# Two more chunks of gate and up weights decoded in phase A of a fused adaLN and NF4 feed-forward kernel, with phase A reordered

## The diff under test

Phase A takes 24 gate and up units and two down units instead of 20 and two; the ring of stationaries grows from 10 to 12 chunks, and `wt` shrinks from two buffers to one. Ten of the 16 tiles now turn two units. In phase A, the adapter matmuls of the unit left over from the tile before move ahead of the turning of the rows, and the tile's own unit is turned earlier or later against `ffn_z` as shown. The setup decodes 8 passes ahead instead of 12, and each tile 13 instead of 10 or 11. In phase B the units are dealt out anew, each is decoded 0.8 instead of 0.5 slots ahead of its turn, and the adapter matmuls stand before the last chunk of `down` instead of in its middle.

```diff
-    ST = 10
+    ST = 12
...
-    UNITS = [(kind, c) for c in range(10) for kind in "gu"]
+    UNITS = [(kind, c) for c in range(12) for kind in "gu"]
...
-        [("d", 3), ("d", 4), ("d", 5), ("d", 6), ("g", 10), ("u", 10)],
-        [("d", 7), ("g", 11), ("d", 8), ("u", 11), ("d", 9), ("d", 10), ("g", 12), ("u", 12), ("g", 13)],
-        [("d", 11), ("u", 13), ("d", 12), ("g", 14), ("d", 13), ("u", 14), ("d", 14), ("g", 15), ("u", 15), ("g", 16)],
-        [("d", 15), ("u", 16), ("d", 16), ("g", 17), ("d", 17), ("u", 17), ("g", 18), ("u", 18), ("d", 18)],
-        [("d", 19), ("g", 19), ("d", 20), ("u", 19), ("d", TAIL), ("g", 20), ("u", 20), ("t", TAIL)],
+        [("d", 3), ("d", 4), ("d", 5), ("d", 6), ("g", 12), ("u", 12), ("g", 13)],
+        [("d", 7), ("u", 13), ("d", 8), ("g", 14), ("d", 9), ("u", 14), ("d", 10), ("g", 15)],
+        [("d", 11), ("u", 15), ("d", 12), ("g", 16), ("d", 13), ("u", 16), ("d", 14), ("g", 17)],
+        [("d", 15), ("u", 17), ("d", 16), ("g", 18), ("d", 17), ("u", 18), ("d", 18), ("g", 19)],
+        [("d", 19), ("u", 19), ("d", 20), ("g", 20), ("d", TAIL), ("u", 20), ("t", TAIL)],
...
         PLACE_A[t, 0] = len(PLACE_A)
-        if t % 3 == 0:
+        if 5 * t % 8 < 5:
             PLACE_A[t, 1] = len(PLACE_A)
...
-    STEPS_SETUP = 12
-    STEPS_A = [11 if t < 12 else 10 for t in range(NT)]
+    STEPS_SETUP = 8
+    STEPS_A = [13] * NT
...
-    AHEAD = 0.5
+    AHEAD = 0.8
...
-        wt = sb("wt", [P, 2, DC, P], F32)
+        wt = sb("wt", [P, DC, P], F32)
...
+        def left_over(t):
+            return PLACE_A.get((t, 1), PLACE_A.get((t, 0)))
...
@@ ScalarE, copy of a turned unit
-                wait(act, ga_mm, m - 1)
-                act.activation(wt[:, m % 2, :, :], ps_t[:, :].rearrange("p (q i) -> p q i", q=DC), ACT.Copy
+                wait(act, ga_mm, m)
+                act.activation(wt[:, :, :], ps_t[:, :].rearrange("p (q i) -> p q i", q=DC), ACT.Copy
...
@@ ScalarE, a tile of phase A
-                some_lines(at, 3)
+                if (t - 1, 1) in PLACE_A:
+                    evac_unit(PLACE_A[t - 1, 1])
+                some_lines(at, 2)
+                if is_gu(left):
+                    evac_ga(left)
+                some_lines(at + 2, 3)
                 if t > 0:
                     evac_x1t(t - 1)
-                some_lines(at + 3, 4)
-                if b_before is not None and UNITS[b_before][0] != "d":
-                    evac_ga(b_before)
-                evac_unit(a)
-                some_lines(at + 7, 2)
+                some_lines(at + 5, 4)
                 if t + 1 < NT:
                     evac_y(t + 1, 0)
+                evac_unit(a)
                 some_lines(at + 9, STEPS_A[t] - 9)
                 at += STEPS_A[t]
-                if UNITS[a][0] != "d":
+                if b is not None and is_gu(a):
                     evac_ga(a)
-                if b is not None:
-                    evac_unit(b)
...
@@ VectorE, a tile of phase A
-                some_steps(at, 4)
+                some_steps(at, 5)
                 sum_x1(t, 0)
-                some_steps(at + 4, 4)
-                if UNITS[a][0] == "d":
-                    low_wd(a)
-                some_steps(at + 8, 1)
+                some_steps(at + 5, 4)
                 if t + 1 < NT:
                     low_y(t + 1, 0)
                 some_steps(at + 9, 1)
+                if UNITS[a][0] == "d":
+                    low_wd(a)
...
@@ TensorE, a tile of phase A
                 ffn_z(t, 0, 0)
+                if is_gu(left):
+                    adapter_ga(left)
+                ffn_z(t, 0, 1)
                 if t > 0:
                     turn_x1(t - 1, a)
-                ffn_z(t, 0, 1)
                 if t + 1 < NT:
                     cond_y(t + 1)
-                if b_before is not None and UNITS[b_before][0] != "d":
-                    adapter_ga(b_before)
+                ffn_z(t, 1, 0)
                 turn_unit(a, t)
-                ffn_z(t, 1, 0)
                 if t > 0:
                     adapter_bx(t - 1)
...
-                if UNITS[a][0] != "d":
+                ffn_z(t, 1, 1)
+                if b is not None and is_gu(a):
                     adapter_ga(a)
-                ffn_z(t, 1, 1)
                 if b is not None:
                     turn_unit(b, t)
...
@@ TensorE, a slot of phase B
-                    down(g, t, range(chunks // 2))
+                    down(g, t, range(chunks - 1))
                     if before is not None and UNITS[before][0] != "d":
                         adapter_ga(before)
-                    down(g, t, range(chunks // 2, chunks))
+                    down(g, t, range(chunks - 1, chunks))
```

More of the change, by code:

```diff
@@ L172, in adaln_ffn @@
         w_stage = [sb("w_stage0", [P, DC, P], F32, setup)] + w_late
+        lbq = sb("lbq", [P, DC, P], F32, setup)
         setup.close()
@@ L196, in adaln_ffn @@
         phase_a.close()
-        lb = wt[:, 0, :, :].rearrange("p (n q) r -> p n (q r)", n=NAD)
-        lbq = wt[:, 1, :, :]
+        lb = wt.rearrange("p (n q) r -> p n (q r)", n=NAD)
         lbt = xs[:, XS - 1, :]
@@ L296, in adaln_ffn, with is_gu @@
         WD_HI, WD_LO = (wd_early_hi, wd_late_hi), (wd_early_lo, wd_late_lo)
+        def is_gu(n):
+            return n is not None and UNITS[n][0] != "d"
+        def left_over(t):
+            return PLACE_A.get((t, 1), PLACE_A.get((t, 0)))
         def chunk_no(g, b, k):
@@ L461, in split_bx @@
                 pool.tensor_tensor(lo, bx_f[:, :], hi.bitcast(F32), ALU.subtract).then_inc(bx_split, 1)
-            def is_gu(n):
-                return n is not None and UNITS[n][0] != "d"
             pool.wait_ge(ids_in, 16)
@@ L477, in _ @@
                     store_x1(t - 1)
-                if t > 0 and is_gu(PLACE_A.get((t - 1, 1))):
-                    split_ga(PLACE_A[t - 1, 1])
+                if is_gu(left_over(t - 1)):
+                    split_ga(left_over(t - 1))
                 if t > 0:
                     split_bx(t - 1)
-                if is_gu(PLACE_A[t, 0]):
+                if (t, 1) in PLACE_A and is_gu(PLACE_A[t, 0]):
                     split_ga(PLACE_A[t, 0])
@@ L589, in _ @@
             for jc in range(DC):
-                some_lines(at, 2 if jc < 4 else 1)
-                at += 2 if jc < 4 else 1
+                some_lines(at, 1)
+                at += 1
                 evac_w(jc)
@@ L604, in _ @@
             for t in range(NT):
-                a, b, b_before = PLACE_A[t, 0], PLACE_A.get((t, 1)), PLACE_A.get((t - 1, 1))
+                a, b, left = PLACE_A[t, 0], PLACE_A.get((t, 1)), left_over(t - 1)
                 if t > 0:
                     evac_y(t, 1)
-                some_lines(at, 3)
+                if (t - 1, 1) in PLACE_A:
[4 more added lines that the diff above has]
+                some_lines(at + 2, 3)
                 if t > 0:
                     evac_x1t(t - 1)
-                some_lines(at + 3, 4)
-                if b_before is not None and UNITS[b_before][0] != "d":
-                    evac_ga(b_before)
-                evac_unit(a)
-                some_lines(at + 7, 2)
+                some_lines(at + 5, 4)
                 if t + 1 < NT:
                     evac_y(t + 1, 0)
+                evac_unit(a)
                 some_lines(at + 9, STEPS_A[t] - 9)
                 at += STEPS_A[t]
-                if UNITS[a][0] != "d":
+                if b is not None and is_gu(a):
                     evac_ga(a)
-                if b is not None:
-                    evac_unit(b)
             def silu(g, b, k):
@@ L645, in _ @@
             act.wait_ge(z_mm, 4 * NT)
+            if (NT - 1, 1) in PLACE_A:
+                evac_unit(PLACE_A[NT - 1, 1])
             silu(0, 0, 0)
@@ L765, in _ @@
             dve.wait_ge(lw_ready, 2)
-            dve.tensor_copy(lbq.rearrange("p q (n r) -> p q n r", n=NAD),
+            dve.tensor_copy(lbq[:, :, :].rearrange("p q (n r) -> p q n r", n=NAD),
                             lb.rearrange("p n (q r) -> p q n r", q=DC)).then_inc(lb_scaled, 1)
-            some_steps(0, 2)
-            at = 2
+            at = 0
             for jc in range(DC):
-                some_steps(at, 2 if jc < 2 else 1)
-                at += 2 if jc < 2 else 1
+                some_steps(at, 1)
+                at += 1
                 low_w(jc)
@@ L927, in adapter_ga @@
                 for q in range(DC):
-                    ins = pe.matmul(ga_bank(n), ad_at[:, q, :, :].rearrange("p n r -> p (n r)"), wt[:, m % 2, q, :],
+                    ins = pe.matmul(ga_bank(n), ad_at[:, q, :, :].rearrange("p n r -> p (n r)"), wt[:, q, :],
                                     start=q == 0, stop=q == DC - 1)
```

## The computation

```python
# layer 0: a 64x64 matrix per sample, then a dense layer with LoRA
y  = einsum('bct,bcd->bdt', x, cond_weights[id0])
x1 = x + (y @ W.T + bias + sum_n (y @ A_n.T) @ (B_n * 2 * lora_weights[n]).T)
# layer 1: an adapter of rank 16 per sample, then a gated FFN of 2752 hidden units with 4-bit weights
Bx = einsum('bni,bri->bnr', x1, B[id1]);  c = einsum('bnr,bor->bno', Bx, A[id1])
Wg, Wu, Wd = (NF4[codes] * scales, one scale per 64 codes)     # gate, up: 2752x1024; down: 1024x2752
out = x1 + (silu(c @ Wg.T) * (c @ Wu.T)) @ Wd.T
```

## Where the time went without the edit

| | before |
|---|---|
| median of 3 runs | 1100.68 us (1100.24 to 1100.74) |
| profiled execution, its own time | 1100.7 us |
| span of the profile | 1099.0 us |
| TensorE (PE) busy | 1026.5 us, 93% |
| VectorE (DVE) busy | 813.6 us, 74% |
| ScalarE (ACT) busy | 806.4 us, 73% |
| GpSimd (POOL) busy | 213.1 us, 19% |
| the chain that ended last, by engine | PE 54%, DVE 24%, ACT 10%, issue 9% |

### Its profile

The page is one execution under the profiler, slowest core; times in us unless marked ns, Lnnn a source line. Parts: engine busy times, 40 slices in busy tenths (PEclk is TensorE's granted clock), DMA queues, the critical chain, the costliest instruction groups (busy, mean ns, idle before and its releaser), DMA issues.

```text
span 1099.0 us, 14511 instructions
## 1 busy us (share of the span) xinstructions
PE 1026.5 (93%) x5352; PEld 861.5 (78%) x5352; DVE 813.6 (74%) x815; ACT 806.4 (73%) x961; POOL 213.1 (19%) x285
## 2 busy tenths in 40 slices
PE   4899999999999889899999999999989999899995
PEld 3588888988888767778778778787878877788884
DVE  4778887878787788778888888888887788871220
ACT  4767777776677788878888888888888888863341
POOL 4003223232221111111111111121111211122111
PEclk9899999999999998999999999999999999999998
DMA  9735444464342366565645446455554645534667
GB/s 245 220 96 137 102 124 116 109 154 110 85 98 58 58 115 111 100 115 96 115 82 92 96 96 115 97 95 96 102 100 87 116 80 103 106 58 68 107 114 115
DMA packets 62950, 117.89 MB, mean 107 GB/s; under 512 B 6272, under 2 KB 38544, under 8 KB 62880
## 3 DMA queue, kind: packets, MB, share of 16 engines
q0 software_dynamic: 17504, 59.80, 34.7%
q1 hardware_dynamic: 44048, 56.11, 17.7%
q10 hardware_dynamic: 1328, 1.05, 0.3%
HBM read 58.22 MB, written 67.11 MB: 114 GB/s over the span
## 4 chain that ended last, share of the span: by engine, by line
PE 54%; DVE 24%; ACT 10%; issue 9%; SPq 2%; DMA 1%; DVEq 0%; POOL 0%; ACTq 0%
DVE val L692 12%; PE ps_z L1009 12%; PE ps_y L1009 11%; PE ps_z L886 10%; PE ps_gu L991 6%; DVE val L694 5%; ACT ring L525 5%; PE ps_t L928 3%; PE ps_t L920 3%; PE ps_gu L928 3%; ACT inter L629 2%; PE ps_y L875 2%; PE ps_gu L903 2%; DVE val L711 1%; DVE wd_late_lo L736 1%
## 5 line engine op out<-in xcount | busy, mean ns | idle before, releaser
L525 ACT ACTIVATE ring<-codes 128x1024 f32<-128x1024 int32 x455 | 455.4, 1053 | 119.2 <-DVE val L692 114.5
L692 DVE TENSOR_TENSOR val<-val,ring 128x1024 f32<-128x1024 f32 x260 | 318.1, 1223 | 15.2 <-issue 0.2
L694 DVE SCALAR_TENSOR_TENSOR val<-ring,val 128x1024 f32<-128x1024 f32 x195 | 238.0, 1220 | 11.1 <-ACT ring L525 2.5
L819 DVE TENSOR_TENSOR inter<-ps_gu,inter 128x512 f32<-128x512 f32 x88 | 60.7, 690 | 149.6 <-ACT inter L629 149.6
L497 POOL DMA_DIRECT2D out<-staged x96 | 82.6, 860 | 379.0 <-ACT staged L643 375.1
L886 PE MATMUL ps_z<-we_hi,y_hi 128*128 128x512 f32 x256 | 105.5, 412 | 3.6 <-DVE y_lo L744 3.6
L886 PE MATMUL ps_z<-we_hi,y_lo 128*128 128x512 f32 x256 | 101.1, 395 | 0.0
L886 PE MATMUL ps_z<-we_lo,y_hi 128*128 128x512 f32 x256 | 100.9, 394 | 0.0
L629 ACT ACTIVATE inter<-ps_gu 128x512 f32<-128x512 f32 x88 | 51.7, 587 | 62.9 <-PE ps_gu L991 62.3
L920 PE MATMUL ps_t<-ident,val 128*128 128x128 f32 x520 | 70.9, 280 | 20.0 <-DVE val L711 19.1
L1009 PE MATMUL ps_y<-wd_late_hi,in_hi 128*128 128x512 f32 x256 | 82.1, 402 | 6.9 <-DVE in_lo L825 5.5
(11 more groups left out here) (117 smaller groups left out, 1829.8 us busy)
## 6 DMA issues: line engine op xcount, KB each, us to landing
out<-staged POOLq DMA_DIRECT2D x96, 512.0 KB, 5.3
codes<-in_L_ffn_gate_codes SPq DMA_DIRECT2D x21, 512.0 KB, 3.5
codes<-in_L_ffn_up_codes SPq DMA_DIRECT2D x21, 512.0 KB, 3.7
codes<-in_L_ffn_down_codes SPq DMA_DIRECT2D x21, 512.0 KB, 4.0
xs<-in_x SPq DMA_DIRECT2D x16, 512.0 KB, 3.6
out<-in_L_ffn_bias SPq DMA_DIRECT2D x4, 2048.0 KB, 13.2
out<-xs POOLq DMA_DIRECT2D x16, 512.0 KB, 5.5
w_stage<-in_L_ffn_W SPq DMA_DIRECT2D x8, 512.0 KB, 9.9
```

The lines of the kernel that those rows point to most:

```text
L525: act.activation(ring[:, (k - 1) % RING, :], codes[:, n % 2, :], ACT.Identity, bias=offset, scale=slope).then_inc(lines, 1)
L692: ins = dve.tensor_tensor(v, v, line, pick)
L694: ins = dve.scalar_tensor_tensor(out=v, in0=line, scalar=add, in1=v, op0=ALU.add, op1=pick)
L819: dve.tensor_tensor(inter[:, q % 2, :], ps_u[:, :], inter[:, q % 2, :], ALU.mult).then_inc(inter_ready, 1)
```

## Measured

Change in run time: -1.5%.

The changed kernel takes 1083.2 us (median of 4 runs, 1082.8 to 1084.9) against 1100.7 us; the ratio is 0.9846 with a 95% interval of 0.983 to 0.9861, 17.5 us less.

The account below looks back on a forecast made before the run. The prediction took TensorE to bound every stage, with VectorE's decode causing its waits in phase B. Its sum: 1100.7 + 3.5 (phase A) + 2 (first group) - 1.5 (setup) - 16.5 (middle groups) = about 1088 us, range 1077 to 1098.

Parts of the forecast that it names:

- Its reason for phase B: Middle groups of phase B: lighter VectorE load, earlier decode, later adapter matmuls take back about 16.5 of 23 us of waits.
- the rival's mechanism: Phase A turns VectorE-bound: the decode has no lead left; late units hold the single buffer and TensorE's queue.
- 3.5 us of new waits: Phase A: VectorE at about 92% still fits under TensorE's 315 us, with less slack; 3 to 4 us of waits.
- The strongest way to the other side: Phase A VectorE-bound, one more microsecond per tile over 16 tiles, fuller first group: 1106 us; slower by over 0.2%: 0.10.
- Its other half: Phase A: every late unit holds the single buffer of turned weights and TensorE's in-order queue; no size of its own.
- The setup: Before phase A: decoding four passes less ahead may save 1 to 2 us, entered as 1.5 in the sum.
- The first group: First group of phase B: seven units for six, no relief, may add 2 us.

## Afterwards

### Why the prediction was right, and where its terms were wrong

**The main cause.** The kernel became 17.5 us faster because its four middle groups of phase B stopped waiting for the decode of the 4-bit weights. They had 36 units to decode and now have 31. The stage fell from 537.3 to 492.7 us: 13.0 us is TensorE work that went elsewhere, and 31.6 us is delay that vanished: 20.4 us of TensorE's idle time and 11.2 us in which it was busy but slow. Load explains most of that delay: in the kernel before, with about a sixth of the columns left out of VectorE's merging passes in these groups, they took 524.8 us, and with ScalarE's lines cut as well 511.1 us. So 26 of the 32 us come back by lightening the two engines' decode alone, 12.5 with VectorE and 13.7 more with ScalarE. That cut was a little smaller than the change's (40 of 46 us of VectorE time, 32 of 42 of ScalarE's). Decoding 0.8 instead of 0.5 slots ahead and moving the adapter matmuls behind more of `down` give 2.6 us (with both put back the groups took 495.3 us); about 3 us of the 32 are not told apart. ScalarE's lines were not cut alone, so its share without VectorE's is not known.

**The direction and the size: right.** The prediction said 1088 us within 1077 to 1098, faster with a chance of 0.84. It was 1083.2.

**Its reason for phase B: right, but sized at half.** It took back 16.5 of the 23 us of waits that the trace names in the middle groups. The runs show 31.6 us net of moved work. Two things failed in that term. Nearly all of the waits went: TensorE's idle time there fell from 23.5 to 3.1 us. And waits cost more than the idle time that they are booked with: TensorE's busy time fell by 24.2 us, 11 more than the moved work. About 5 of the 11 us are the clock, by an estimate from the trace: in the kernel before it was at its lower level, 1.2 GHz, for 10.2 us of these groups, just after stops of TensorE, and matmuls took nearly twice as long from one to the next there (427 against 227 ns); in the changed kernel it stayed at 2.4 GHz. Of the other 6, about 3 are the matmul before each stop, by another estimate (22 stops before, 5 after): it is booked as busy for about 389 ns, past its step of 227. What is left no run tells apart. The step counted idle time where it should have compared the stage with its TensorE work alone.

**Phase A: the rival's mechanism was real, and its size was missed.** The prediction gave phase A 3.5 us of new waits, because VectorE's 289 us would fit under TensorE's 315. Net of the moved work it lost 18.4 us. With only half the columns merged in phase A's 26 units, and everything else as changed, that stage took 312.5 us instead of 337.9: VectorE's passes cost 25.4 us there, although VectorE was busy only 298 of 338 us. The strongest way to the other side had named this: phase A held by VectorE, at about a microsecond per tile more. It came true at 1.15 us per tile (18.4 over 16), and the kernel was still faster, since the middle groups gave twice what was booked. Its other half, that the single buffer holds things up, is not what the trace shows: in phase A no wait is listed for ScalarE's copies into that buffer. What failed is the reading of busy shares as slack. VectorE and ScalarE wait for each other through a ring of five lines and in-order queues. In phase A of the changed kernel ScalarE's copy of `y` stands behind lines that wait for VectorE, VectorE's next pass stands behind that copy, and TensorE waits behind both; at 88% busy there was no slack left.

The Trainium skill, Perfetto Trace Analysis, section "Identifying the Most-Contended Engine", ranks VectorE, ScalarE and GpSimd by occupancy, but TensorE by its matmul work against the peak and by the busy share of its weight loads, not by its matmul busy time; the first of these two no trace here gives. The prediction set VectorE's 289 us against 315 us of matmul busy time. TensorE's weight loads in phase A were 268.5 us before and 279 after, less than VectorE's 289. In the stages that the runs changed, the traces agree with that ranking; "idle" is TensorE's:

| stage | VectorE | ScalarE | weight loads | idle, us |
|---|---|---|---|---|
| phase A, before | 81% | 71% | 87% | 4.7 |
| phase A, after | 88% | 77% | 83% | 19.7 |
| phase A, after, with half the merging | 66% | 83% | 89% | 0.7 |
| middle groups, before | 80% | 81% | 79% | 23.5 |
| middle groups, before, with VectorE's passes cut | 74% | 83% | 81% | 15.3 |
| middle groups, before, with ScalarE's lines cut too | 76% | 79% | 83% | 6.1 |
| middle groups, after | 78% | 80% | 84% | 3.1 |

TensorE idles little where its weight loads rank first. The same page, section "Identifying Performance Opportunities", tells to improve the most-contended engine; this agrees, since with VectorE's passes cut ScalarE ranked first, and cutting its lines gave 13.7 us more. The margins are small (80, 81 and 79% in the middle groups before), so the ranking supports the chain of waits and does not replace it.

**An untold gain inside phase A.** With the units left as before but the new order and the single buffer kept, phase A took 302.1 us against 309.1. So the 28.8 us by which it grew are 7.0 us gained, 10.4 us of TensorE work and 25.4 us of decode. The prediction had expected the one buffer to cost waits; at the old load it did not.

**The setup and the first group.** The setup was to save 1 to 2 us and saved 1.8. The first group was to lose 2 us beyond its extra unit's work and lost nothing (0.7 us less). TensorE idled there as long as before (11.9 and 11.6 us), but the clock was at its lower level for 3.4 us instead of 10.2.

**How the errors met.** Phase A came out 14.9 us worse than forecast and the middle groups 15.1 us better. The total was near by luck, because these two cancel, and not because the terms were known.

### What to carry to other kernels

Where two engines decode for a third through a short ring, moving work from a stage that waits to one that doesn't pays twice in the first (the waits, and the slower matmuls after them) and may cost in the second before its engines read 100% busy: here at 88%. Take the size from the stage's length less the bounding engine's own work, and from the chain of waits; and set the other engines' busy time against TensorE's weight loads rather than its matmul busy time. A schedule tuned for one load can be wrong for another: with the old dealing of units the middle groups took 14.7 us longer under the earlier decode and the later adapter matmuls (the single buffer came with them, but copies into it did not wait for it), and with the new dealing the same two edits gained 2.6 us. When forecasting a sum of large opposite terms, size each stage for itself, since a right total proves little.

### What the hardware showed that was not expected

GpSimd's small operations became slow when they started beside certain VectorE passes. The 128x128 subtraction that makes the low half of a stationary (`st_lo`) had a median of 462 ns in phase A before, and 1319 ns after. What decides is the pass that VectorE runs as the subtraction starts. Two of them, in the kernel after:

```profile
110.49 0.69 DVE L751 TENSOR_TENSOR y_lo<-ps_y,y_hi 128x512 fp32r<-128x512 f32 x1 [1.78 <-ACT y_hi L576]
110.53 0.46 POOL L446 TENSOR_TENSOR st_lo<-ga_f,st_hi 128x128 fp32r<-128x128 f32 x1
...
112.83 3.93 DVE L701 SCALAR_TENSOR_TENSOR val<-ring,val 128x1024 f32<-128x1024 f32 x3
...
115.75 1.33 POOL L446 TENSOR_TENSOR st_lo<-ga_f,st_hi 128x128 fp32r<-128x128 f32 x1
```

The first starts beside a pass that reads one of its inputs from PSUM (`ps_y`) and takes 0.46 us. The second starts in a decode pass, whose inputs both lie in SBUF, and ends 0.32 us after that pass. So it is with all 23 of them in phase A after: 14 start in a decode pass and take 1318 to 1336 ns, nine start beside a pass that reads PSUM and take 454 to 467. Before, 3 of 20 start in a decode pass (1311 to 1324 ns) and 17 do not (449 to 466), six of these with VectorE idle for their whole length. With the merging halved, those that start in a half pass take 782 to 792 ns, and one in a scaling pass of whole width 1322. How busy VectorE is does not decide it: with the units left as before and the new order kept the median in phase A was 1318 ns, though VectorE was busy 85% of it against 81% before. The new order puts most of these operations into decode passes.

The Trainium skill, SBUF — State Buffer, section "SBUF: two separate sides", says that a VectorE instruction with two SBUF inputs and a GpSimd instruction that reads SBUF share ports, and that whichever starts first holds them for its whole instruction; these times agree. VectorE's own merging pass grew by only 8 ns on average (1223 to 1231), and no wait that the trace lists for phase A ended with one of these subtractions.
